# Layer 0 of a four-layer kernel: sixteen second factors made by TensorE, thirteen tiles loaded

**Trace summary.** How to read it: one execution, slowest core, us unless ns; L and a number is a source line. 1 busy time by engine, 2 the same in 40 slices (tenths; PEclk the granted TensorE clock), 3 DMA queues, 4 the chain that set the end, 5 groups by cost and what they waited for, 6 DMA issues and landing times.

```text
span 302.2 us, 2875 instructions; the slowest of 8 cores (298.8 to 302.2 us)
## 1 busy us (share of the span) xinstructions
PE 255.3 (84%) x1006; PEld 132.5 (44%) x1006; DVE 183.3 (61%) x377; ACT 86.8 (29%) x179; POOL 48.9 (16%) x26
## 2 busy tenths in 40 slices
PE   1969995856499939999999999999699989978972
PEld 1445531212133303434556458888354426634730
DVE  3689528643379932579497432227629865679663
ACT  1141200000200000088486351233266632235202
POOL 2236409200000010236200000000302900000000
PEclk9979997999979987999999999999999999998977
DMA  6994899999989810000000000000000000000000
GB/s 129 270 351 157 284 286 301 308 259 244 243 291 277 277 46 2 0 0 0 0 3 0 1 0 2 2 0 1 8 0 2 1 0 0 0 2 0 0 1 26
DMA packets 10694, 28.51 MB, mean 94 GB/s; under 512 B 1963, under 2 KB 4243, under 8 KB 10675
## 3 DMA queue, kind: packets, MB, share of 16 engines
q1 hardware_dynamic: 10675, 28.28, 32.6%
HBM read 27.29 MB, written 0.98 MB: 94 GB/s over the span
## 4 chain that ended last, share of the span: by engine, by line
PE 56%; DMA 12%; DVE 12%; SPq 9%; ACT 5%; issue 3%; POOL 2%; DVEq 0%; ACTq 0%; POOLq 0%
PE px L492 12%; DMA ring<-pool_dram 9%; SPq L438 6%; PE px L524 3%; DMA arena<-k_sel_dram 3%; PE px L588 3%; PE pa L635 3%; PE pb L653 3%; PE pb L620 2%; SPq L415 2%; PE pc L583 2%; POOL arena L1697 2%; DVE pb L1261 1%; PE pb L654 1%; PE pc L600 1%
## 5 line engine op out<-in xcount | busy, mean ns | idle before, releaser
L492 PE MATMUL px<-ring,wsym 128*96 128x512 f32 (+1 forms) x148 | 71.6, 634 | 20.0 <-DVE ring L1239 14.6
L1239 DVE TENSOR_TENSOR ring<-rep,ring 128x1024 f32<-128x1024 f32 x30 | 41.8, 1410 | 24.6 <-DMA ring<-pool_dram 24.3
L492 PEld LDWEIGHTS px<-ring,wsym 128*96 128x96 f32 (+1 forms) x148 | 24.5, 172 | 64.8 <-issue 32.9
L1335 DVE TENSOR_TENSOR arena<-pa,k_tri 128x256 f32<-128x256 f32 x16 | 6.7, 421 | 18.3 <-PE pa L635 18.3
L1261 DVE SCALAR_TENSOR_TENSOR pa<-arena,cols,pa 128x1024 f32<-128x1024 f32 x12 | 15.5, 1290 | 0.4
L898 ACT ACTIVATE arena<-k_two,cols 128x128 f32<-128x128 f32 x6 | 1.9, 388 | 43.3 <-DMA arena<-w_dram 43.3
L1665 POOL TENSOR_TENSOR arena<-arena 128x1152 f32<-128x1152 f32 (+2 forms) x4 | 9.3, 2328 | 29.6 <-DMA arena<-pair_mt_dram 29.6
L1691 POOL MEMSET arena<- 128x3468 f32 x1 | 3.0, 2987 | 67.9 <-DVE stats L1359 67.9
L524 PE MATMUL px<-arena,ring 128*128 128x512 f32 x32 | 13.9, 592 | 0.0
L588 PE MATMUL px<-w_dt,arena 128*128 128x384 f32 x32 | 13.1, 490 | 0.0
L448 PE MATMUL pc<-idle 128*128 128x512 bf16 x45 | 13.0, 436 | 0.0
(11 more groups left out here) (285 smaller groups left out, 475.5 us busy)
## 6 DMA issues: line engine op xcount, KB each, us to landing
ring<-pool_dram SPq DMA_DIRECT2D x30, 512.0 KB, 11.8
wsym<-pair_w_dram SPq DMA_DIRECT2D x2, 576.0 KB, 9.8
arena<-pair_m_dram SPq DMA_DIRECT2D x2, 576.0 KB, 11.3
arena<-pair_wt_dram SPq DMA_DIRECT2D x2, 576.0 KB, 12.8
arena<-pair_mt_dram SPq DMA_DIRECT2D x2, 576.0 KB, 14.2
pool_dram<-pooled SPq DMA_DIRECT2D x6, 128.0 KB, 6.3
arena<-k_sel_dram SPq DMA_DIRECT2D x1, 480.0 KB, 10.2
x<-x_dram SPq DMA_DIRECT2D x2, 192.0 KB, 3.3
```

The source lines that it names most:

```text
L492: return mm(px[0:C, h * HL:(h + 1) * HL], wsym[0:n, t * C:(t + 1) * C], slot(t, n)[:, h * HL:(h + 1) * HL], start=(t == 0), stop=(t == NPA ...
L1239: v.tensor_tensor(slot(n), row(rep, PAIRS[n][1]), second, mul).then_inc(ev["pair_pp"], 1)
```

**Timings so far.**

| | before |
|---|---|
| median of 3 runs | 305.0 us (303.95 to 306.38) |
| the profiled execution | 303.99 us, span 302.2 us on its slowest core |
| PE busy | 255.3 us (84%) |
| DVE busy | 183.3 us (61%) |
| ACT, POOL busy | 86.8 us (29%), 48.9 us (16%) |
| moved by DMA | 28.51 MB |
| the longest parts of the chain of waits | PE px L492 12%, DMA ring<-pool_dram 9%, SPq L438 6% |

**Reference program.**

```python
s = reduce_window(x, 0.0, add, (1, 1, 3, 3), (1, 1, 1, 1), pad 1)   # x after the group norm
p = (s / 9).reshape(n, c, h * w).transpose(0, 2, 1)
wm = weight * mask                                   # (96, 96, 96)
t = einsum('nlc,ocd->nlod', p, wm)
y = einsum('nlod,nld->nlo', t, p) + bias             # sum over c, d of p[c] p[d] wm[o, c, d]
```

**Patch.** The pairs are cut into other tiles, in another order. Sixteen distinct second factors serve 24 tiles (eight of them serve two tiles each); TensorE makes all sixteen, two from `p_high` and `p_low` as before, fourteen with a single matmul per half against `stack`, which holds the high and the low part of a group of 32 channels above each other, with a pattern that adds the two. Six loads within SBUF fill `stack`. The other 13 tiles are loaded, through four slots of their own; the made ones share three. The loads of parts 2 and 3 of the weights go behind the copy of the pooled image to DRAM and the first factors; the weights of the later layers follow in groups of nine. ScalarE spreads the one-hot patterns out of a table of 96 by 128 in place of loading all of them.

```diff
-OFF01 = [[(p // 4, Q + 4 * t + p % 4) for p in range(128)] for t in range(8)]
-OFF2 = [[(p // 2, 2 * Q + 2 * t + p % 2) for p in range(128)] for t in range(16)]
 DIAG = [[[(Q * j + p // 4, Q * j + (p // 4 + 4 * t + p % 4) % Q) for p in range(128)] for t in range(4)] for j in range(3)]
 OPPOSITE = [(Q * j + a, Q * j + (a + Q // 2) % Q) for j in range(3) for a in range(Q)]
-PAIRS = [(OFF01[t], 0) for t in range(8)] + [(OFF2[t], 3) for t in range(16)] \
-    + [(DIAG[j][t], j) for j in range(3) for t in range(4)] + [(OPPOSITE, None)]
+def off_diagonal(first, second, t):
+    return [(Q * first + p // 4, Q * second + 4 * t + p % 4) for p in range(128)], first, (second, t)
+def pair_tiles():
+    diagonal = iter([(DIAG[j][t], j, None) for j in (0, 2, 1) for t in range(4)])
+    tiles = [off_diagonal(0, 2, 0), off_diagonal(0, 2, 1)]
+    for t in range(8):
+        tiles += [off_diagonal(0, 1, t), off_diagonal(2, 1, t), next(diagonal)]
+        tiles.append(off_diagonal(0, 2, t + 2) if t < 6 else next(diagonal))
+    return tiles + list(diagonal) + [(OPPOSITE, None, None)]
+PAIRS = pair_tiles()
...
-NSEL = 6
+CHOSEN = list(dict.fromkeys(source for _, _, source in PAIRS if source))
+NCHOSEN, DIRECT = len(CHOSEN), 2
+FIRST_USE = [min(n for n in range(NPAIR) if PAIRS[n][2] == c) for c in CHOSEN]
+LAST_USE = [max(n for n in range(NPAIR) if PAIRS[n][2] == c) for c in CHOSEN]
+BY_DMA = [n for n in range(NPAIR) if PAIRS[n][2] is None]
+def bank_of(s):
+    return s % 2 if s < 4 else (2, 0, 1)[(s - 4) % 3]
+MADE = [n for n in range(NPAIR) if PAIRS[n][2] is not None]
+SLOT = [3 + BY_DMA.index(n) % 4 if n in BY_DMA else MADE.index(n) % 3 for n in range(NPAIR)]
+def before_in_slot(n):
+    return max((m for m in range(n) if SLOT[m] == SLOT[n]), default=None)
+def before_in_bank(s):
+    return max((r for r in range(s) if bank_of(r) == bank_of(s)), default=None)
 PARTS = (0, 5, 13, 25, NPAIR)
 NPC = len(PARTS) - 1
-REPS = (0, 3, 1, 2)
-def rep_rows(r):
-    return [p // 2 if r == 3 else Q * r + p // 4 for p in range(128)]
+REPS = (0, 2, 1)
+NHOT = 1 + DIRECT + 1 + 8
+HOT_REP, HOT_ROWS = 1 + DIRECT, 2 + DIRECT
...
-PREPARE = 22
-SPREAD, PER = 11, 3
+PREPARE = 26
+PER = 9
...
+            stack = first.enter_context(nc.sbuf_tensor("stack", [C, 3 * L], F32R))
+            one_hot = first.enter_context(nc.sbuf_tensor("one_hot", [C, NHOT * 128], F32R))
...
-            return ring[0:rows, (n % NRING) * L:(n % NRING + 1) * L]
+            return ring_at(SLOT[n], rows)
+        def ring_at(i, rows=128):
+            return ring[0:rows, i * L:(i + 1) * L]
...
-        pool_sum, sel_psum = rows(20, 1, C), (pb, pc)
+        KC["k_hot"] = rows(23.5, (C + Q) / L, C)
+        pool_sum, sel_psum = rows(24, 1, C), (pb, pc, pa)
...
+            def low_parts():
+                sp.wait_ge(ev["split"], 2)
+                for j in range(3):
+                    sp.dma_start(stack[Q:2 * Q, j * L:(j + 1) * L].bitcast(F32), p_low[j * Q:(j + 1) * Q, :].bitcast(F32)).then_inc(ev["stack_in"], 16)
+            def second_factor(n):
                 sp.wait_ge(ev["pool_out"], 6 * 16)
-                for n in tiles:
-                    if n >= NRING:
-                        sp.wait_ge(ev["pair_mm"], n - NRING + 1)
-                    if n < 8:
-                        src = pool_rows(2 * Q + 4 * n, [0, Q], [L, 4])
-                    elif n < 24:
-                        src = pool_rows(4 * Q + 2 * (n - 8), [0, 2 * Q], [L, 2])
-                    elif n < NPAIR - 1:
-                        src = pool_rows(2 * Q * ((n - 24) // 4) + 4 * ((n - 24) % 4), [L, Q], [L, 4])
-                    else:
-                        src = pool_rows(Q // 2, [2 * Q * L, 3], [L, Q])
-                    sp.dma_start(slot(n, len(PAIRS[n][0])), src).then_inc(ev[f"ring{n % NRING}"], 16)
+                if before_in_slot(n) is not None:
+                    sp.wait_ge(ev["pair_mm"], before_in_slot(n) + 1)
+                if n < NPAIR - 1:
+                    c, d = PAIRS[n][0][0]
+                    src = pool_rows(2 * Q * (c // Q) + d - c, [L, Q], [L, 4])
+                else:
+                    src = pool_rows(Q // 2, [2 * Q * L, 3], [L, Q])
+                sp.dma_start(slot(n, len(PAIRS[n][0])), src).then_inc(ev[f"ring{SLOT[n] - 3}"], 16)
             load()
             sp.dma_start(KC["k_grp"][:, :], k["k_grp"][:, :]).then_inc(ev["setup_g"], 16)
+            sp.dma_start(KC["k_hot"], k["k_hot"][:, :]).then_inc(ev["setup_g"], 16)
             pair_weights(0)
-            sp.dma_start(KC["k_sel"], k["k_sel"][:, :]).then_inc(ev["sel_in"], 16)
             pair_weights(1)
+            low_parts()
+            spread()
+            second_factor(BY_DMA[0])
+            second_factor(BY_DMA[1])
             pair_weights(2)
-            spread()
-            second_factors(range(NSEL, NRING + 2))
+            second_factor(BY_DMA[2])
+            second_factor(BY_DMA[3])
             pair_weights(3)
-            second_factors(range(NRING + 2, SPREAD))
             others = [(W[n][:, :], w[n][:, :]) for n in W]
-            others += [(KC[n][:, :], k[n][:, :]) for n, _, _ in CONSTS if n not in ("k_grp", "k_sel")]
+            others += [(KC[n][:, :], k[n][:, :]) for n, _, _ in CONSTS if n not in ("k_grp", "k_hot")]
             for i in (2, 3):
                 others += [(bkv[i][:, :], w[f"b_kv{i}"].broadcast_to([128, 2 * C])),
                            (w1_in[:, (i - 2) * HID:(i - 1) * HID], w[f"w_1_{i}"][:, :]),
                            (z[0][:, (i - 2) * 3 * C:(i - 1) * 3 * C], w[f"w_2_{i}"][:, :])]
-            for t in range(SPREAD, NPAIR):
-                second_factors((t,))
-                at = PER * (t - SPREAD)
-                for dst, src in others[at:at + PER]:
+            for m, n in enumerate(BY_DMA[4:]):
+                for dst, src in others[PER * m:PER * (m + 1)]:
                     sp.dma_start(dst, src).then_inc(ev["setup_w"], 16)
+                second_factor(n)
             store()
...
+                def choose(q, block, out, last):
+                    for h, cs in halves:
+                        ins = mm(out[:, cs], one_hot[:, q * 128:(q + 1) * 128], stack[:, block * L + h * HL:block * L + (h + 1) * HL],
+                                 start=True, stop=True)
+                    ins.then_inc(ev[last], 1)
                 keep_warm(28)
                 pe.wait_ge(ev["one_hot"], 1)
                 select(0, pa, "rep_ps")
-                for t in range(2):
-                    select(len(REPS) + t, sel_psum[t], "sel_ps")
+                for t in range(DIRECT):
+                    select(1 + t, sel_psum[t], "sel_ps")
+                chosen_at = [max(LAST_USE[before_in_bank(s)] - 1 if before_in_bank(s) is not None else 1, 0) for s in range(NCHOSEN)]
                 def pair_product(t, h):
@@ -497,14 +551,22 @@
                         if t == PARTS[i]:
                             pe.wait_ge(ev["wsym" if i < 2 else "wsym_late"], i % 2 + 1)
-                    if 1 <= t < len(REPS):
-                        pe.wait_ge(ev["rep_sb"], t)
-                        select(t, pa, "rep_ps")
                     pe.wait_ge(ev["pair_pp"], t + 1)
-                    if t + 2 < NSEL:
-                        select(len(REPS) + t + 2, sel_psum[t % 2], "sel_ps")
+                    if t == 0:
+                        pe.wait_ge(ev["zeroed"], 3)
+                        pe.wait_ge(ev["stack_in"], 6 * 16)
+                    if t + 1 < len(REPS):
+                        pe.wait_ge(ev["rep_sb"], t + 1)
+                        choose(HOT_REP, REPS[t + 1], pa, "rep_ps")
+                    for s in range(DIRECT, NCHOSEN):
+                        if chosen_at[s] == t:
+                            r = before_in_bank(s)
+                            if r is None:
+                                pe.wait_ge(ev["rep_sb"], len(REPS))
+                            else:
+                                pe.wait_ge(ev["pair_pp"], LAST_USE[r] + 1)
+                            choose(HOT_ROWS + CHOSEN[s][1], CHOSEN[s][0], sel_psum[bank_of(s)], "sel_ps")
                     if t < NPAIR - LATE:
...
-                act.wait_ge(ev["sel_in"], 16)
-                fn(one_hot[:, :], KC["k_sel"][:, :], ACT.Copy).then_inc(ev["one_hot"], 1)
+                def spots(first, n=1):
+                    return one_hot[:, first * 128:(first + n) * 128].rearrange("p (t a b) -> p t a b", t=n, b=4)
+                def each(cols4):
+                    return cols4.rearrange("p (t a b) -> p t a b", t=1, b=1).broadcast_to([C, 1, Q, 4])
+                def whole(cols4, n=1):
+                    return cols4.rearrange("p (t a b) -> p t a b", t=n, a=1).broadcast_to([C, n, Q, 4])
+                act.wait_ge(ev["setup_g"], 32)
+                every, pair = KC["k_hot"][:, 0:C], KC["k_hot"][:, C:C + Q]
+                fn(spots(0), each(every[:, 0:Q]), ACT.Copy)
+                for t in range(DIRECT):
```

(77 more changed lines are left out.)

**Predicted.** The supply of second factors bounded layer 0; afterwards VectorE would. 19 + 43 + 4 + 7 + 5.6 + 3 + 2 = 83.6 us, about 30 below 113.5; with shorter closing matmuls about 32 us gained: 273 us, range 264 to 284.

**After the run.** Run time went down by 3.7%.

The kernel took 293.33 us (median of 4 runs, 291.62 to 294.27) against 305.0 before: a ratio of 0.9627, 95% interval 0.9584 to 0.9671. The forecast was 273 us, 264 to 284, so the direction held and the size did not: 11.7 us came where 32 were expected. The runs further down were each timed beside the kernel before on their own chip (303.18 or 302.82 us there), so they are compared with the 293.33 us by their ratios, and in the traces by the time at which layer 0 ends.

The account below looks back on a forecast made before the run.

Parts of the forecast that it names:

- So I time VectorE.: Layer 0 after the change: VectorE sets the time, with 37 products of 1.16 us, 43 us in all.
- 4 for symmetrising: Layer 0, on VectorE's path: symmetrising part 1 of the weights takes 4 us, an estimate from the timeline.
- 7 for preparation: Layer 0, on VectorE's path: preparation takes 7 us, an estimate from the timeline.
- 5.6 for GpSimd: Layer 0: four products took 10.26 us while GpSimd ran, 5.6 us more than 4 x 1.16, kept once.
- 3 for tile 13: Layer 0: TensorE waits about 3 us at tile 13 for part 2 of the weights and GpSimd's work on it.
- the forecast's 34: Layer 0: part 2 of the weights lands near 34 us, before 9.3 us of GpSimd work.
- The last factor, 2 us: End of layer 0: the last second factor waits for tile 32's products, costing 2 us.
- The start at 19 us: Layer 0: VectorE's products start near 19 us instead of 21.81, thanks to the smaller pattern load.
- The closing matmuls at 5.2 us: End of layer 0: the 12 closing matmuls shrink from 7.21 to about 5.2 us, TensorE no longer idling before them.
- The rival: Layer 0: TensorE and VectorE take turns, 37 x 2.6 = 96 us, kernel at 307 us; chance of within 1%: 0.02.

**Why the gain was a third of the forecast.**

**Main cause.** The gain ended where TensorE had no idle time left. The change took 18 of 31 loads off the DMA engines, so the second factors were there in time, but what stood right behind that limit was TensorE. Before, it idled 20.0 us ahead of its product matmuls; after, 9.3 us, all of it before the last tile. Those 10.7 us are most of the gain; the matmuls' mean record fell from 634 to 617 ns as well, 148 x 17 ns = 2.5 us, since pauses had lowered the granted clock (0.89 from 45 to 60 us before, 1.00 after). Against them stands a product stream that starts 3.1 us later (27.27 against 24.18 us, on the slowest cores). Sum: 10.7 + 2.5 - 3.1 = 10.1 us, against 9.5 us by which layer 0 ended earlier in the profiled executions (111.2 against 120.7 us). That TensorE is the pace after the change was shown by load on either side: 6.6 us more of one-hot matmuls made the ratio to the kernel before 0.9819 in place of 0.9627, 5.9 us; 15.0 us more of VectorE's work, behind tiles 3 to 24, left it at 0.9622.

**"So I time VectorE."** This is the step that failed. The forecast took VectorE's 1.16 us a product as the pace once the loads were gone, and never added up TensorE. The trace before had it: 148 matmul records for 37 tiles, four records a tile, spaced 0.43 us in a busy stretch, 1.72 us a tile. Its chain of waits has, for one tile:

```profile
27.90 1.72 PE px L492 x4
```

With the one-hot matmuls of a new second factor, 0.47 us for every two tiles, it is 1.95 us a tile after the change, above VectorE's 1.16. Only over the last tiles does VectorE, with the preparation between its products, take as long: 1.84 us a product from 79.95 to 92.81 us, against TensorE's 1.72 without one-hot matmuls. The lead that VectorE had by then kept TensorE busy. The Trainium skill, "FP8 and Floating Point Precision", section "TensorE Precision Notes", has "True FP32: 4 passes through PE array". The trace agrees: 512 columns in the one-hot matmuls, which take fp32r, cost 0.47 / 2 = 0.24 us, and in the fp32 products 0.86 us, 3.7 times as much. From the first product (22.44 us) to the end of the last but one (94.0) there are 71.6 us; the forecast's terms for that stretch, 43 less one product of 1.16, 4 for symmetrising, 7 for preparation, 5.6 for GpSimd and 3 for tile 13, make 61.4. So 10.2 us are missing here. It would have been 18.8 without the last two terms, which did not show and so hid part of the miss by luck.

**The extra terms for GpSimd and for tile 13.** The forecast added 5.6 us for products that GpSimd slows, and 3 us in which TensorE waits at tile 13 for part 2 of the weights. GpSimd slowed single products of VectorE (2.72 and 3.12 us for one, at 47 and 55 us), yet TensorE did not stop: VectorE had slack. Only products with both factors in SBUF were slowed. Those with the second factor in PSUM took 1.22 us while GpSimd ran, and the change had just turned 24 of the 37 tiles into such ones (6 before). Part 2 of the weights had landed at 43.7 us and not at the forecast's 34 (its own terms, 4.8 MB at 290 GB/s from 16 us on, make 32.6) and was ready at 52.5, much later than the 43 implied; TensorE came to tiles 12 and 13 at 54.25 us, later still. Neither term showed.

**The last factor, 2 us.** The forecast gave 2 us to VectorE's wait for it. It was 8.45 us, with the load in flight for 9.5. It can be issued only when tile 32 is contracted, as forecast; what was not seen is that this one load of 3 x 32 rows keeps few DMA engines busy: a share of 0.13 over 9.4 us with nothing else moved. Cut into three loads of 32 rows at the same point, the same bytes were there in 3.4 us with a share of 0.51 over the last 2.5 of them, TensorE's wait fell from 9.3 to 3.1 us, and the kernel took 286.56 us (ratio 0.9485). The Trainium skill, "DMA: Bandwidth & Descriptors", section "Rules for kernel authors", says that the number of engines is set by the slowest dimension of the access patterns whose size is not 1, so a leading dimension of less than 16 confines the whole load to at most that many; here it is 3. The trace agrees: a share of 0.20 while it was moving (96 to 98 us) is 3.2 engines of 16. The sign stood in the trace before, where the last tile waited 4.91 us at a time in which little else was moved (a share of 0.14 from 108 to 112 us). Missed here: 6.4 us.

**The start at 19 us.** The forecast let VectorE's products start there, 2.8 us earlier than before, since the pattern load is smaller. They started at 22.44 (at 20.10 to 22.04 us on the other seven cores). Products on VectorE wait for statistics, pooling and the first one-hot matmuls. One wait did go: before, VectorE stood 3.23 us waiting for ScalarE, which had waited for the big pattern table until 14.2 us. But as much came in its place: the small pattern table sits in the same wait as the group table and arrived at 7.20 us, so the first matmul of the group norm ran at 7.29 us (5.76 before); the pooling met GpSimd's weights (one addition took 2.03 us in place of 1.21, one tiny operation 1.78 in place of 0.16). And nearly all of the one-hot matmuls ahead of the products ran at the lower of the two clock levels: the windows' granted clock from 18 to 26 us was 0.59, against 0.79 before. Missed: 3.4 us.

**The closing matmuls at 5.2 us.** The forecast had the last twelve matmul records at 5.2 us, no longer behind a pause. They took 7.54, again behind a pause: the clock granted from 98 to 108 us was 0.50, the 1.2 GHz level. With the last load cut in three, behind a pause of 3.1 us, they still took 7.06. Missed: 2.3 us. The four misses, 10.2 + 6.4 + 3.4 + 2.3, make 22.3 us; layer 0 ended 22.6 us later than the terms gave (83.6 + 5.2 = 88.8 against 111.4).

**What held.** Bandwidth was the limit before: with 9 MB fewer VectorE's waits for loads all but vanished (24.3 to 1.1 us), and with 9.4 MB of unread traffic put back behind the first factors the kernel took 331.75 us, with TensorE idle two thirds of the stretch from 75 to 90 us. Layers 1 to 3 did not change (181.3 and 181.1 us). The rival, a lock-step that gives everything back, did not occur: VectorE waits for TensorE, but from 27 to 94 us no matmul waited for VectorE.

**What stays open.** How much a faster TensorE would bring. With the last factor loaded early, half of TensorE's products for 32 tiles left out brought layer 0 only 1.4 us (0.5 on the median core), while tile 20's load, queued behind nine loads of weights, came 7.0 us late. In the kernel after itself, without the moved load, leaving out products was not tried. Open too is why the part behind layer 0, which that edit does not touch, took 4.4 us longer at a lower granted clock.

**What to carry to other kernels.**

When a change lifts the limit of one engine, add up every other engine's work over the same stretch before trusting the sum. Records per tile times their spacing in a gapless stretch is enough for TensorE, and the largest of these sums is the floor. Test the floor from both sides: a little extra work on the suspected engine has to show in full, on the others not at all. And look at a load that nothing can hide, such as the last of a ring, by itself: its share of the DMA engines tells whether its shape or its bytes cost the time.

**What the runs showed of the hardware.**

- 384 KB in one load of 3 x 32 rows took 9.5 us on otherwise quiet DMA engines, in three loads of 32 rows 3.4 us. Moved to a busy stretch it was no longer waited for itself, but the kernel became no faster than with the three loads (286.11 and 286.56 us).
- While GpSimd ran, products of VectorE with both factors in SBUF took 2.72 and 3.12 us, those with the second factor in PSUM (`pa`, `pb`, `pc`) 1.21 and 1.22. VectorE and GpSimd in the kernel after the change:

```profile
47.30 2.72 DVE L1323 TENSOR_TENSOR ring<-rep,ring 128x1024 f32<-128x1024 f32 x1
50.14 1.22 DVE L1323 TENSOR_TENSOR ring<-rep,pa 128x1024 f32<-128x1024 f32 x1
...
55.12 3.12 DVE L1323 TENSOR_TENSOR ring<-rep,ring 128x1024 f32<-128x1024 f32 x1
58.17 1.21 DVE L1323 TENSOR_TENSOR ring<-rep,pc 128x1024 f32<-128x1024 f32 x1
```

```profile
49.08 3.43 POOL L1756 TENSOR_TENSOR wsym<-wsym,arena 128x1152 f32<-128x1152 f32 x1
54.54 2.62 POOL L1751 TENSOR_TENSOR arena<-arena 128x1152 f32<-128x1152 f32 x1 [2.04 <-DMA arena<-pair_mt_dram]
57.12 3.61 POOL L1753 TENSOR_TENSOR wsym<-wsym,arena 128x1152 f32<-128x1152 f32 x1
```

- Behind a pause of 2.28 us TensorE ran at the lower clock level. Timeline of TensorE with the last factor loaded early, and two windows of it (busy times of PE, PEld, DVE, ACT and POOL, then granted clock, DMA share, GB/s):

```profile
96.25 3.58 PE L549 MATMUL px<-ring,wsym 128*96 128x512 f32 x4 [2.28 <-DVE rep L1331]
99.67 1.02 PE L549 MATMUL px<-rep,wsym 96*96 96x512 f32 x2
100.53 1.88 PE L549 MATMUL px<-ring,wsym 128*96 128x512 f32 x4
```

```profile
98.00:100.00 2.00, 2.00 (x4) 0.73 (x3) 0.00 (x0) 0.00 (x0) 0.00 (x0) 0.60 0.00 0
100.00:104.00 4.00, 4.00 (x12) 1.62 (x10) 2.13 (x3) 0.00 (x0) 0.00 (x0) 1.00 0.00 0
```

Four matmul records took 3.58 us right behind the pause and 1.88 us once the clock was back. On core 4 the same four took 2.39 us behind a pause of the same 2.28 us.
- Copies that read DRAM and write DRAM were dear to their neighbours: with 18 of 512 KB added, loads of 512 KB landed 20.0 us after their issue, against 9.1, and the DMA engines moved 171 GB/s at a share of 0.95 from 75 to 90 us, against 276 at 0.96 in the kernel before.
